# Four steps' k-v sums in one burst and five k-v buffers, with fewer output, statistics and mixing buffers

## The chip, the cores and the metric

One core of a Trainium2 chip runs the whole kernel. The metric is the device time of one execution in microseconds (us); the time before is the median of three runs.

## What is computed

`x` has 8 images of 256 channels and 128 x 128 positions. A group norm over 32 groups is followed by a linear-attention block with 16 heads of 16 channels, and its result is added to `x`. Cut to what matters:

```python
y = _gn(x)
qkv = einsum('bchw,oc->bhwo', y, w_qkv) + b_qkv
q, k, v = split(qkv.reshape(b, n, HEADS, -1), 3, axis=-1)
k = _layernorm(k, kln_w, kln_b)          # over the 16 channels of a head
v = _layernorm(v, vln_w, vln_b)
kv = einsum('bnhd,bnhe->bhde', k, v) / n # the k-v sums, over all positions
out = x + einsum('bnhd,bhde->bnhe', q, kv)
```

The k-v sums of an image must be complete before any of its output can be made. Since q is linear in `y`, the kernel folds the q weights, the k-v sums and the residual into one 256 x 256 mixing matrix per image, so that the output is that matrix times the normalised image.

## The kernel before

A **step** is 256 positions; an image has 64 steps (`ISTEPS`), the program 512 (`STEPS`). An image passes twice through TensorE (PE): in its own 64 steps it is normalised, split into two fp16 parts (high and low, kept in `ring` for 72 steps), and projected onto k and v; 69 steps later (`SHIFT`) the kept parts are multiplied by the mixing matrix. So while image b is projected, image b-1 is mixed. Every engine has its own instruction list, written as a loop over steps; the order inside a step is fixed by hand, and semaphores tie the lists together.

For one step s, by engine:

- PE, `project` (lines 641 to 654): 12 fp16 matmuls of 480 columns into `prod` (two steps deep). `mix` (674 to 687): six fp16 matmuls of 512 columns into `blend`. `accumulate` (656 to 672): 16 fp32 matmuls, which the trace records as 32, of 32 x 32 blocks into `acc`, where the k-v sums of an image grow.
- VectorE (DVE), `add_bias` (540 to 548): bias added, PSUM to the `kv` buffer; it waits until `accumulate` has emptied that buffer (`kv_done`). `sum_squares` (550 to 554), `invert` (556 to 558, of the step before), and the group-norm statistics of the next image's chunks (`chunk_stats`, 491 to 494), 64 chunks spread over 53 of the 64 steps.
- ScalarE (ACT): `normalise`, `squares`, `evacuate` (374 to 383, `blend` to an output buffer), `high`, `roots`, in this order.
- GpSimd (POOL): `sigmas` (292 to 300), `low` of a step two ahead, `scale_v` (302 to 307), which divides v by both deviations and lets `accumulate` go (`v_scaled`).
- SyncE (SP) issues all DMAs of the loop in one order: `load_unit` (two steps of x for the own pass, into `xa`), `load_chunk` (a chunk of the next image for the statistics, into `xs`), `store`.

Buffers: three each of `kv`, `xs` and output `o_sb`; two mixing matrices (`m_hi`, `m_lo` by image parity).

PE's list for a step is: mix, then (in some steps) the small matmuls of the image boundary, then `accumulate` of the step three earlier (`ACC`), then the two halves of `project`. At an image boundary (steps 1 to 4 of the next image) DVE reads the sums (`read_sums`), PE multiplies them with the q weights (`multiply_u`), ACT copies the product, PE makes the mixing matrix (`multiply_m`, which adds a diagonal matrix `d_mat` for the residual), DVE splits it into high and low (`split_m`), and PE and DVE make the output's shift (`multiply_shift`, `out_shift`). In step 10 `fold_rows` and in step 12 `fold` prepare the scale of the next mixing matrix, `d_mat` among it.

Of the kernel before, what the change touches and what calls it, by code (L numbers as in the profile page):

```python
# [8 lines left out]
J = D - 1  # L9
# [10 lines left out]
GT = 2  # L20
# [10 lines left out]
ACC = 3  # L31
RING = 72
FREE = 8
KVS = 3
XAS = 3
XSS = 3
OUTS = 3
# [24 lines left out]
def build(nc, x, w_qkv, b_qkv, kln_w, kln_b, vln_w, vln_b, consts, out):  # L62
# [7 lines left out]
    with ctx:  # L70
# [13 lines left out]
        sigma = sb("sigma", [P, KVS, GT, 2 * HEADS], fp32)  # L84
        sig_kv = sb("sig_kv", [P, KVS, GT, HEADS], fp32)
        inv_kv = sb("inv_kv", [P, KVS, GT, HEADS], fp32)
# [9 lines left out]
        d_mat = sb("d_mat", [P, 2, P], fp32)  # L96
        s_mat = sb("s_mat", [P, 2, P], fp32)
        u_mat = sb("u_mat", [P, 2, C + 1], fp32)
        m_hi = sb("m_hi", [P, 2, 2, HALVES, P], fp16)
        m_lo = sb("m_lo", [P, 2, 2, HALVES, P], fp16)  # L100
# [70 lines left out]
        stored = [sem(f"stored{i}") for i in range(OUTS)]  # L171
# [21 lines left out]
        s_ready = sem("s_ready")  # L193
        u_prod = sem("u_prod")
# [33 lines left out]

        def chunks(j):

            n = 2 * IUNITS
            return range(n * min(j, STATS_OVER) // STATS_OVER, n * min(j + 1, STATS_OVER) // STATS_OVER)

        @block.sync
        def _(sp):
# [17 lines left out]
            def store(k):  # L253
                b, u, half = k // ISTEPS, k % ISTEPS // 2, k % 2
                sp.wait_ge(evacuated, k + 1)
                sp.dma_start(out_v[b, :, half, u * UNIT:(u + 1) * UNIT], o_sb[:, k % OUTS, :])\
                  .then_inc(stored[k % OUTS], 16)
# [15 lines left out]
            for i in range(OUTS):  # L273
                sp.wait_ge(stored[i], 16 * len(range(i, STEPS, OUTS)))

        @block.gpsimd
        def _(pool):
# [14 lines left out]
            def sigmas(s):  # L292
                pool.wait_ge(sigma_ready, s + 1)
                i = s % KVS
                nc.gpsimd.tensor_tensor(kv[:, i, :, :, J], sigma[:, i, :, :],  # L295
                                        eps_h[:, None, :].to_broadcast([P, GT, 2 * HEADS]),
                                        ALU.add).then_inc(pool_sig, 1)
                pool.wait_ge(pool_sig, s + 1)
                nc.gpsimd.tensor_tensor(sig_kv[:, i, :, :], kv[:, i, :, 0:HEADS, J],
                                        kv[:, i, :, HEADS:, J], ALU.mult).then_inc(sig_kv_ready, 1)  # L300

            def scale_v(s):
                pool.wait_ge(inv_ready, s + 1)
                i = s % KVS
                v = kv[:, i, :, HEADS:, :]
                nc.gpsimd.tensor_tensor(v, v, inv_kv[:, i, :, :, None].to_broadcast([P, GT, HEADS, D]),  # L306
                                        ALU.mult).then_inc(v_scaled, 1)
# [12 lines left out]
        def _(act):  # L320
# [48 lines left out]
            def roots(s):  # L369
                act.wait_ge(summed, s + 1)  # L370
                t = sigma[:, s % KVS, :, :]
                nc.scalar.activation(t, t, ACT.Sqrt, scale=1.0 / (D - 1)).then_inc(sigma_ready, 1)  # L372

            def evacuate(k):
# [6 lines left out]
                nc.scalar.activation(o_sb[:, k % OUTS, :], blend[:, half, :], ACT.Identity,  # L381
# [38 lines left out]
        def _(dve):  # L420
# [112 lines left out]
            def fold(b):  # L533
                dve.wait_ge(fold_prod, b + 1)
                dve.tensor_tensor(l_sc[:, :, :], l_mat[:, :, :],
                                  small[:, 0:2 * P].rearrange("p (g c) -> p g c", g=2), ALU.mult)
# [13 lines left out]
            def sum_squares(s):  # L550
                dve.wait_ge(squared, s + 1)
                dve.tensor_reduce(sigma[:, s % KVS, :, :],  # L552
# [3 lines left out]
            def invert(s):  # L556
                dve.wait_ge(sig_kv_ready, s + 1)
                dve.reciprocal(inv_kv[:, s % KVS, :, :], sig_kv[:, s % KVS, :, :]).then_inc(inv_ready, 1)  # L558

            def read_sums(b):  # L560
                dve.wait_ge(kv_done, ISTEPS * (b + 1))
# [3 lines left out]
            def split_m(b):  # L565
                dve.wait_ge(m_prod, b + 1)
                hi = m_hi[:, b % 2, :, :, :].rearrange("p g a c -> p (g a c)")
                lo = m_lo[:, b % 2, :, :, :].rearrange("p g a c -> p (g a c)")
# [3 lines left out]
            def out_shift(b):  # L572
                i = b % 2
                dve.wait_ge(shift_prod, b + 1)
                own(dve.tensor_tensor(shift[:, i, :], small[:, 0:HALVES], total[:, i, :], ALU.mult))
# [7 lines left out]
            for w in range(STEPS + 4):  # L583
# [22 lines left out]
                if j == 2 and b >= 1:  # L606
                    split_m(b - 1)
                if j == 3 and b >= 1:
# [3 lines left out]
        def _(pe):  # L612
# [43 lines left out]
            def accumulate(s):  # L656
                pe.wait_ge(v_scaled, s + 1)
                if s % ISTEPS == 0 and s > 0:
                    pe.wait_ge(s_ready, s // ISTEPS)
                    pe.wait_ge(u_ready, 2 * (s // ISTEPS))  # L660
                i = s % KVS
                for t in range(GT):
                    for g in range(2):
                        for r in range(0, P, PACK):
                            h = 8 * g + r // D
                            ins = pe.matmul(acc[r:r + PACK, g * P + r:g * P + r + PACK],  # L666
                                            kv[:, i, t, h:h + PACK // D, :],
                                            kv[:, i, t, HEADS + h:HEADS + h + PACK // D, :],
                                            start=s % ISTEPS == 0 and t == 0 and g == 0,
                                            stop=s % ISTEPS == ISTEPS - 1 and t == GT - 1,  # L670
                                            skip_group_check=True)
                ins.then_inc(kv_done, 1)

            def mix(k):
# [6 lines left out]
                for a in range(HALVES):  # L681
                    hi, lo = ring[:, r:r + 2, 0, a, :], ring[:, r:r + 2, 1, a, :]
                    pe.matmul(blend[:, half, :], m_hi[:, b % 2, half, a, :], hi, start=a == 0, stop=False)  # L683
                    pe.matmul(blend[:, half, :], m_hi[:, b % 2, half, a, :], lo, start=False, stop=False)  # L684
                    ins = pe.matmul(blend[:, half, :], m_lo[:, b % 2, half, a, :], hi, start=False,  # L685
# [18 lines left out]
            def multiply_m(b):  # L704
                pe.wait_ge(u_ready, 2 * (b + 1))
                pe.wait_ge(folded, b + 1)
                for g in range(2):
                    for a in range(HALVES):
                        o = small[:, g * C + a * P:g * C + (a + 1) * P]
                        ins = pe.matmul(o, u_mat[:, g, a * P:(a + 1) * P], l_sc[:, g, :], start=True, stop=a != g)  # L710
                        if a == g:
                            ins = pe.matmul(o, ident[:, :], d_mat[:, g, :], start=False, stop=True)
                ins.then_inc(m_prod, 1)

            def multiply_shift(b):
                pe.wait_ge(m_ready, b + 1)
                for g in range(2):
                    ins = pe.matmul(small[:, g:g + 1], l_sc[:, g, :], u_mat[:, g, C:C + 1], start=True, stop=True)
# [4 lines left out]
            for s in range(STEPS + SHIFT):  # L723
# [19 lines left out]
                if s < STEPS:  # L743
                    project(s, 1)

# [48 lines left out]
```

## Time and profile before

| | us |
|---|---|
| median of three runs (2336.7 to 2337.57) | 2336.88 |
| the profiled execution | 2337.18 |
| its span | 2335.5 |
| PE busy | 2214.2 |
| DVE, ACT, POOL busy | 1675.6, 1633.2, 1426.1 |

The granted TensorE clock was 1.0 of the full 2.4 GHz over the whole span. A row of the timeline gives the start from the beginning of the span, the length, the engine, the line, what is written and read, and in brackets how long the engine stood idle before and what ended that. Matmuls overlap, so from one matmul to the next the starts count, not the lengths.

### The profile page before, as it was taken

How to read it: one execution, taken by the hardware profiler on the slowest of the kernel's cores; microseconds unless marked ns; L12 is line 12 of the kernel's file. 1: busy time of each engine (PE TensorE's matmuls, PEld its weight loads, DVE VectorE, ACT ScalarE, POOL GpSimd, SP SyncE). 2: the span in 40 equal slices, each digit the busy share in tenths (PEclk: the TensorE clock that was granted, in tenths of full speed). 3: DMA queues.
4: the chain of work that ended last, by engine and by line, in shares of the span. 5: the costliest groups of instructions: out<-in, count | busy, mean ns of one | idle time of the engine just before them, and what ended most of it. 6: DMA issues, size and time to landing. Idle time of an engine off the chain costs nothing.

```text
span 2335.5 us, 62603 instructions
## 1 busy us (share of the span) xinstructions
PE 2214.2 (95%) x25924; PEld 1084.7 (46%) x25924; DVE 1675.6 (72%) x2284; ACT 1633.2 (70%) x2588; POOL 1426.1 (61%) x2057
## 2 busy tenths in 40 slices
PE   2288899999999999999999999999999999999999
PEld 1144444444544445444544445444454445444444
DVE  3799987777787767777677777877677776666620
ACT  0267777777777777777777777777777777777755
POOL 0178876666666666666666666666666666666620
PEclk9999999999999999999999999999999999999999
DMA  8033326664566645665466645666456653333335
GB/s 311 23 91 98 119 65 194 203 202 152 173 199 204 208 145 179 200 199 186 150 201 198 211 154 173 197 203 203 150 178 204 204 182 127 115 126 128 119 132 197
DMA packets 206523, 391.32 MB, mean 168 GB/s; under 512 B 20640, under 2 KB 21920, under 8 KB 206240
## 3 DMA queue, kind: packets, MB, share of 16 engines
q1 hardware_dynamic: 203520, 385.95, 51.0%
q8 instruction: 204, 3.34, 0.6%
q10 hardware_dynamic: 2720, 1.38, 0.2%
q14 instruction: 79, 0.65, 0.1%
HBM read 253.04 MB, written 134.22 MB: 166 GB/s over the span
## 4 chain that ended last, share of the span: by engine, by line
PE 86%; DVE 8%; ACT 3%; DMA 1%; issue 1%; ACTq 1%; POOL 1%; POOLq 0%; DVEq 0%
PE prod L650 18%; PE prod L652 16%; PE prod L651 15%; PE blend L683 9%; PE blend L685 9%; PE blend L684 9%; PE acc L666 7%; DVE sigma L552 2%; DVE kv L544 2%; ACT sq L366 2%; DVE stats L433 1%; DMA ring<-in_L_conv_kln_b 1%; DVE stats L494 1%; PE prod L618 0%; ACTq L327 0%
## 5 line engine op out<-in xcount | busy, mean ns | idle before, releaser
L544 DVE TENSOR_TENSOR kv<-prod,bias 128x960 f32<-128x960 f32 x512 | 592.0, 1156 | 357.4 <-PE prod L652 357.1
L366 ACT ACTIVATE sq<-kv 128x960 f32<-128x960 f32 x512 | 514.9, 1006 | 434.8 <-DVE kv L544 427.1
L650 PE MATMUL prod<-w_hi,ring 128*128 128x480 f16 x2048 | 756.2, 369 | 4.2 <-POOL ring L290 4.2
L651 PE MATMUL prod<-w_lo,ring 128*128 128x480 f16 x2048 | 750.7, 367 | 0.0
L652 PE MATMUL prod<-w_hi,ring 128*128 128x480 f16 x2048 | 750.5, 366 | 0.0
L552 DVE TENSOR_REDUCE sigma<-sq 128x64 f32<-128x960 f32 x512 | 588.6, 1150 | 158.8 <-ACT sq L366 152.9
L306 POOL TENSOR_TENSOR kv<-kv,inv_kv 128x512 f32<-128x512 f32 x512 | 542.0, 1059 | 67.3 <-DVE inv_kv L558 41.5
L295 POOL TENSOR_TENSOR kv<-sigma,eps_h 128x64 f32<-128x64 f32 x512 | 166.4, 325 | 606.4 <-ACT sigma L372 606.4
L290 POOL TENSOR_TENSOR ring<-xa,ring 128x512 f16<-128x512 f32 x448 | 518.9, 1158 | 0.0
L381 ACT ACTIVATE o_sb<-blend,shift,out_scale 128x512 f32<-128x512 f32 x512 | 389.9, 762 | 38.5 <-PE blend L685 35.3
L683 PE MATMUL blend<-ring,m_hi 128*128 128x512 f16 x1024 | 388.1, 379 | 0.9 <-ACT o_sb L381 0.8
L684 PE MATMUL blend<-ring,m_hi 128*128 128x512 f16 x1024 | 388.1, 379 | 0.0
L685 PE MATMUL blend<-ring,m_lo 128*128 128x512 f16 x1024 | 388.1, 379 | 0.0
L351 ACT ACTIVATE xa<-xa,y_shift,y_scale 128x512 f32<-128x512 f32 x448 | 358.9, 801 | 16.9 <-DMA xa<-in_x 16.7
L652 PEld LDWEIGHTS prod<-w_hi,ring 128*128 128x128 f16 x2048 | 200.6, 98 | 215.4 <-issue 1.2
L650 PEld LDWEIGHTS prod<-w_hi,ring 128*128 128x128 f16 x2048 | 200.1, 98 | 186.2 <-POOL ring L290 4.3
L666 PEld LDWEIGHTS acc<-kv 128*32 128x32 f32 x16384 | 177.8, 112 | 233.4 <-issue 175.1
L494 DVE BATCH_NORM_STATS2 stats<-xs 128x6 f32<-128x512 f32 x448 | 281.1, 642 | 0.0
L360 ACT ACTIVATE ring<-xa 128x512 f16<-128x512 f32 x448 | 276.2, 617 | 0.0
L651 PEld LDWEIGHTS prod<-w_lo,ring 128*128 128x128 f16 x2048 | 201.1, 98 | 160.8 <-issue 1.0
L666 PE MATMUL acc<-kv 128*32 128x32 f32 x16384 | 234.8, 199 | 26.7 <-POOL kv L306 26.7
L372 ACT ACTIVATE sigma<-sigma 128x64 f32<-128x64 f32 x512 | 131.2, 256 | 105.6 <-DVE sigma L552 93.2
(101 smaller groups left out, 1043.3 us busy)
## 6 DMA issues: line engine op xcount, KB each, us to landing
out<-o_sb SPq DMA_DIRECT2D x512, 256.0 KB, 3.2
xs<-in_x SPq DMA_DIRECT2D x448, 256.0 KB, 3.1
xa<-in_x SPq DMA_DIRECT2D x224, 512.0 KB, 4.6
ring<-in_x SPq DMA_DIRECT2D x16, 1024.0 KB, 19.6
ring<-in_L_conv_w_qkv ACTq DMA_DIRECT2D x1, 768.0 KB, 17.5
ring<-in_tables ACTq DMA_DIRECT2D x1, 190.0 KB, 6.9
tab<-in_tables ACTq DMA_DIRECT2D x1, 128.0 KB, 3.5
ring<-in_L_conv_vln_w ACTq DMA_DIRECT2D x1, 128.0 KB, 25.8
```

What stands on the lines that cost most here:

```text
L290: nc.gpsimd.tensor_tensor(y_lo(s), step_x(s), y_hi(s), ALU.subtract).then_inc(split_ready, 1)
L306: nc.gpsimd.tensor_tensor(v, v, inv_kv[:, i, :, :, None].to_broadcast([P, GT, HEADS, D]), ALU.mult).then_inc(v_scaled, 1)
L366: nc.scalar.activation(sq[:, :].rearrange("p (t h j) -> p t h j", t=GT, j=J), kv[:, s % KVS, :, :, 0:J], ACT.Square).then_inc(squared, 1)
L544: dve.tensor_tensor(kv[:, s % KVS, :, :, 0:J], prod[:, 2 * (s % 2):2 * (s % 2) + 2, 0:KV].rearrange("p t (h j) -> p t h j", j=J), bias[:, ...
L552: dve.tensor_reduce(sigma[:, s % KVS, :, :], sq[:, :].rearrange("p (t h j) -> p t h j", t=GT, j=J), AX.X, ALU.add).then_inc(summed, 1)
L650: pe.matmul(o, hi, w_hi[:, a, :], start=a == 0, stop=False)
L651: pe.matmul(o, hi, w_lo[:, a, :], start=False, stop=False)
L652: ins = pe.matmul(o, lo, w_hi[:, a, :], start=False, stop=a == HALVES - 1)
L666: ins = pe.matmul(acc[r:r + PACK, g * P + r:g * P + r + PACK], kv[:, i, t, h:h + PACK // D, :], kv[:, i, t, HEADS + h:HEADS + h + PACK // ...
L683: pe.matmul(blend[:, half, :], m_hi[:, b % 2, half, a, :], hi, start=a == 0, stop=False)
L684: pe.matmul(blend[:, half, :], m_hi[:, b % 2, half, a, :], lo, start=False, stop=False)
L685: ins = pe.matmul(blend[:, half, :], m_lo[:, b % 2, half, a, :], hi, start=False, stop=a == HALVES - 1)
```

## The change

`accumulate` now takes four steps at once (`BATCH`). It stands at the end of PE's list for the steps 5, 9, 13, ..., behind `project`, and waits for the scaled v of the last of its four steps. There are five `kv` buffers, and `add_bias` waits for the burst that held the step five earlier. `sigma` and `sig_kv` keep three; the reciprocal is made in place. `d_mat` is gone: the diagonal is written into `s_mat` in step 2 of the next image, once the sums there have been used (`diagonal`, `d_ready`). There is one mixing matrix, so `split_m` moves to step 3 and waits for the last mixing with the old one. `multiply_shift` follows `multiply_m` at once and writes to `acc`. There are two output and two `xs` buffers; in the last image's output the `xs` buffers serve as output buffers too (`out_place`). SP loads a chunk one step ahead instead of two.

```diff
-ACC = 3
+ACC = 2
+BATCH = 4
-KVS = 3
+KVS = 5
+SIGS = 3
-XSS = 3
-OUTS = 3
+XSS = 2
+OUTS = 2
+LAST_OUTS = STEPS - ISTEPS
...
+        def out_place(k):
+            if k < LAST_OUTS:
+                return k % OUTS, k // OUTS
+            i = (k - LAST_OUTS) % (OUTS + XSS)
+            return i, (k - LAST_OUTS) // (OUTS + XSS) + (LAST_OUTS // OUTS if i < OUTS else 0)
+        def batches(n):
+            return (n + BATCH - 1) // BATCH
...
-                b, j = (s + 2) // ISTEPS, (s + 2) % ISTEPS
+                b, j = (s + 1) // ISTEPS, (s + 1) % ISTEPS
                 if b + 1 < B:
                     for c in chunks(j):
...
             def evacuate(k):
...
-                if k >= OUTS:
-                    act.wait_ge(stored[k % OUTS], 16 * (k // OUTS))
+                if k == LAST_OUTS:
+                    act.wait_ge(stats_done, 2 * IUNITS * B)
+                i, before = out_place(k)
+                if before:
+                    act.wait_ge(stored[i], 16 * before)
...
             def fold(b):
...
-                dve.tensor_scalar(d_mat[:, 0, :], ident[:, :], d_row[:, 0:1], None, ALU.mult)
-                dve.tensor_scalar(d_mat[:, 1, :], ident[:, :], d_row[:, 1:2], None, ALU.mult).then_inc(folded, 1)
+            def diagonal(b):
+                dve.wait_ge(u_prod, b + 1)
+                dve.tensor_scalar(s_mat[:, 0, :], ident[:, :], d_row[:, 0:1], None, ALU.mult)
+                dve.tensor_scalar(s_mat[:, 1, :], ident[:, :], d_row[:, 1:2], None, ALU.mult).then_inc(d_ready, 1)
             def add_bias(s):
                 if s >= KVS:
-                    dve.wait_ge(kv_done, s - KVS + 1)
+                    dve.wait_ge(kv_done, batches(s - KVS + 1))
...
             def split_m(b):
                 dve.wait_ge(m_prod, b + 1)
+                if b >= 1:
+                    dve.wait_ge(mixed, ISTEPS * b)
...
+                if j == 2 and b >= 1:
+                    diagonal(b - 1)
+                if j == 3 and b >= 1:
+                    split_m(b - 1)
...
                 if j == 2 and b >= 1:
-                    split_m(b - 1)
-                if j == 3 and b >= 1:
                     out_shift(b - 1)
...
-            def accumulate(s):
-                pe.wait_ge(v_scaled, s + 1)
-                if s % ISTEPS == 0 and s > 0:
-                    pe.wait_ge(s_ready, s // ISTEPS)
-                    pe.wait_ge(u_ready, 2 * (s // ISTEPS))
-                i = s % KVS
-                for t in range(GT):
...
+            def accumulate(first):
+                pe.wait_ge(v_scaled, first + BATCH)
+                if first % ISTEPS == 0 and first > 0:
+                    pe.wait_ge(s_ready, first // ISTEPS)
+                    pe.wait_ge(shift_ready, first // ISTEPS)
+                for s in range(first, first + BATCH):
+                    i = s % KVS
+                    for t in range(GT):
...
             def multiply_m(b):
                 pe.wait_ge(u_ready, 2 * (b + 1))
                 pe.wait_ge(folded, b + 1)
+                pe.wait_ge(d_ready, b + 1)
...
                 if 1 <= b <= B and j == 3:
                     multiply_m(b - 1)
-                if 1 <= b <= B and j == 4:
                     multiply_shift(b - 1)
-                if ACC <= s < STEPS + ACC:
-                    accumulate(s - ACC)
                 if s < STEPS:
                     project(s, 0)
...
+                if s < STEPS + ACC and (s - ACC) % BATCH == BATCH - 1 and s > ACC:
+                    accumulate(s - ACC - BATCH + 1)
```

What this does to the order on PE in an ordinary pair of steps (`blend` is mixing, `acc` accumulating, `prod` projecting; line numbers of the two kernels differ). Before, every step:

```order
L685 MATMUL blend<-ring,m_lo 128x512
L666 MATMUL acc<-kv 32x32 [waits v_scaled]
L666 MATMUL acc<-kv 32x32 x15
L650 MATMUL prod<-w_hi,ring 128x480 [waits biased,split_ready]
L651 MATMUL prod<-w_lo,ring 128x480
```

Now, every fourth step, between its last projection and the next mixing:

```order
L680 MATMUL prod<-w_lo,ring 128x480
L681 MATMUL prod<-w_hi,ring 128x480
L697 MATMUL acc<-kv 32x32 [waits v_scaled]
L697 MATMUL acc<-kv 32x32 x63
L714 MATMUL blend<-ring,m_hi 128x512 [waits evacuated]
```

The accumulation went from in front of each step's projection to behind every fourth one, with four times the matmuls.

DVE at the image boundary, steps 2 and 3 (`sigma<-sq` is the sum of squares that ends a step, `stats<-xs` a chunk's statistics). Before:

```order
L544 TENSOR_TENSOR kv<-prod,bias 128x64x15 [waits projected,kv_done]
L558 RECIPROCAL inv_kv<-sig_kv 128x32 [waits sig_kv_ready]
L494 BN_STATS stats<-xs 128x6 [waits xs_in1]
L552 TENSOR_REDUCE sigma<-sq 128x64 [waits squared]
L569 TENSOR_SCALAR m_hi<-small 128x512 [waits m_prod]
L570 SCALAR_TENSOR_TENSOR m_lo<-small,m_hi 128x512 [waits dve_step]
L544 TENSOR_TENSOR kv<-prod,bias 128x64x15 [waits projected,kv_done]
L558 RECIPROCAL inv_kv<-sig_kv 128x32 [waits sig_kv_ready]
L494 BN_STATS stats<-xs 128x6 [waits xs_in2]
L552 TENSOR_REDUCE sigma<-sq 128x64 [waits squared]
```

Now:

```order
L569 TENSOR_TENSOR kv<-prod,bias 128x64x15 [waits projected,kv_done]
L583 RECIPROCAL sig_kv<-sig_kv 128x32 [waits sig_kv_ready]
L562 TENSOR_SCALAR s_mat<-ident,d_row 128x128 [waits u_prod]
L563 TENSOR_SCALAR s_mat<-ident,d_row 128x128
L516 BN_STATS stats<-xs 128x6 [waits xs_in0]
L577 TENSOR_REDUCE sigma<-sq 128x64 [waits squared]
L602 TENSOR_TENSOR shift<-acc,total 128x2 [waits shift_prod]
L603 TENSOR_TENSOR shift<-shift,gmean 128x2 [waits dve_step]
L569 TENSOR_TENSOR kv<-prod,bias 128x64x15 [waits projected,kv_done]
L583 RECIPROCAL sig_kv<-sig_kv 128x32 [waits sig_kv_ready]
L596 TENSOR_SCALAR m_hi<-small 128x512 [waits mixed,m_prod]
L597 SCALAR_TENSOR_TENSOR m_lo<-small,m_hi 128x512 [waits dve_step]
```

The diagonal came into step 2 ahead of its sum of squares, the split went from the end of step 2 into step 3 ahead of that step's sum of squares, and the shift from step 3 to the end of step 2.

## Rows read from the trace of the kernel before

**Rows 1.** The page: busy us (share of the span) and instructions of each engine.

```profile
PE 2214.2 (95%) x25924; PEld 1084.7 (46%) x25924; DVE 1675.6 (72%) x2284; ACT 1633.2 (70%) x2588; POOL 1426.1 (61%) x2057
```

**Rows 2.** Windows: stretch, us; busy us (instructions) of each engine; clock, DMA.

```profile
107.50:218.00 110.50, 95.81 (x1349) 46.05 (x1347) 105.50 (x143) 78.57 (x126) 85.20 (x124) 1.00 0.31 90
...
600.00:2238.00 1638.00, 1638.00 (x19372) 803.69 (x19370) 1200.26 (x1599) 1208.83 (x1925) 1064.92 (x1530) 1.00 0.54 174
```

**Rows 3.** Timeline of TensorE, steps 269 to 271: start us, length us, instruction.

```profile
1202.37 0.38 PE L683 MATMUL blend<-ring,m_hi 128*128 128x512 f16 x1
...
1203.44 0.38 PE L685 MATMUL blend<-ring,m_lo 128*128 128x512 f16 x1
...
1204.14 0.38 PE L650 MATMUL prod<-w_hi,ring 128*128 128x480 f16 x1
...
1207.97 0.46 PE L666 MATMUL acc<-kv 128*32 128x32 f32 x32
...
1212.19 0.46 PE L666 MATMUL acc<-kv 128*32 128x32 f32 x32
```

**Rows 4.** Timeline, the same burst: records begun by 1203.90, by 1204.00.

```profile
1203.75 0.33 PE L666 MATMUL acc<-kv 128*32 128x32 f32 x16
...
1203.75 0.44 PE L666 MATMUL acc<-kv 128*32 128x32 f32 x29
```

**Rows 5.** Timeline of the engines, step 269.

```profile
1202.64 1.16 DVE L544 TENSOR_TENSOR kv<-prod,bias 128x960 f32<-128x960 f32 x1 [0.28 <-PE prod L652]
...
1204.74 0.76 ACT L381 ACTIVATE o_sb<-blend,shift,out_scale 128x512 f32<-128x512 f32 x1
...
1207.05 1.16 POOL L290 TENSOR_TENSOR ring<-xa,ring 128x512 f16<-128x512 f32 x1
...
1208.35 1.06 POOL L306 TENSOR_TENSOR kv<-kv,inv_kv 128x512 f32<-128x512 f32 x1
```

**Rows 6.** Timeline, first image: adds of steps 16, 33, 48; scaling of step 32.

```profile
164.62 1.15 DVE L544 TENSOR_TENSOR kv<-prod,bias 128x960 f32<-128x960 f32 x1
...
221.59 1.15 DVE L544 TENSOR_TENSOR kv<-prod,bias 128x960 f32<-128x960 f32 x1
...
223.81 1.07 POOL L306 TENSOR_TENSOR kv<-kv,inv_kv 128x512 f32<-128x512 f32 x1
...
271.99 1.15 DVE L544 TENSOR_TENSOR kv<-prod,bias 128x960 f32<-128x960 f32 x1
```

**Rows 7.** Timeline of TensorE and VectorE, steps 256 to 268.

```profile
1149.77 0.46 PE L666 MATMUL acc<-kv 128*32 128x32 f32 x32
...
1150.31 0.42 DVE L562 TENSOR_TENSOR s_mat<-acc,tab 128x256 f32<-128x256 f32 x1 [0.23 <-PE acc L666]
...
1158.11 0.69 DVE L570 SCALAR_TENSOR_TENSOR m_lo<-small,m_hi 128x512 f16<-128x512 f32 x1
...
1198.42 1.16 DVE L544 TENSOR_TENSOR kv<-prod,bias 128x960 f32<-128x960 f32 x1 [0.60 <-PE prod L652]
...
1199.75 0.63 DVE L494 BATCH_NORM_STATS2 stats<-xs 128x6 f32<-128x512 f32 x1
...
1200.62 0.48 DVE L537 TENSOR_SCALAR d_mat<-ident,d_row 128x128 f32<-128x128 f32 x1
...
1201.03 0.28 DVE L538 TENSOR_SCALAR d_mat<-ident,d_row 128x128 f32<-128x128 f32 x1
```

**Rows 8.** Timeline of VectorE: adds of steps 266, 267 (10, 11 of image 4).

```profile
1189.53 1.16 DVE L544 TENSOR_TENSOR kv<-prod,bias 128x960 f32<-128x960 f32 x1 [0.61 <-PE prod L652]
...
1194.44 1.15 DVE L544 TENSOR_TENSOR kv<-prod,bias 128x960 f32<-128x960 f32 x1
```

**Rows 9.** DMA issues of SyncE in step 269; page: stores, median us to landing.

```profile
1204.63 0.33 SPq L250 DMA_DIRECT2D xs<-in_x  x1
...
1205.01 0.43 SPq L256 DMA_DIRECT2D out<-o_sb  x1
...
out<-o_sb SPq DMA_DIRECT2D x512, 256.0 KB, 3.2
```

More of the change, by code:

```diff
@@ L170, in build @@
         xs_in = [sem(f"xs_in{i}") for i in range(XSS)]
-        stored = [sem(f"stored{i}") for i in range(OUTS)]
+        stored = [sem(f"stored{i}") for i in range(OUTS + XSS)]
         stats_done = sem("stats_done")
@@ L193, in build @@
         s_ready = sem("s_ready")
+        d_ready = sem("d_ready")
         u_prod = sem("u_prod")
@@ L272, in _ @@
                     store(s - SHIFT)
-            for i in range(OUTS):
-                sp.wait_ge(stored[i], 16 * len(range(i, STEPS, OUTS)))
+            for k in range(STEPS - OUTS - XSS, STEPS):
+                i, before = out_place(k)
+                sp.wait_ge(stored[i], 16 * (before + 1))
         @block.gpsimd
@@ L377, in evacuate @@
                     act.wait_ge(shift_ready, b + 1)
-                if k >= OUTS:
-                    act.wait_ge(stored[k % OUTS], 16 * (k // OUTS))
+                if k == LAST_OUTS:
+                    act.wait_ge(stats_done, 2 * IUNITS * B)
+                i, before = out_place(k)
+                if before:
+                    act.wait_ge(stored[i], 16 * before)
                 act.wait_ge(mixed, k + 1)
-                nc.scalar.activation(o_sb[:, k % OUTS, :], blend[:, half, :], ACT.Identity,
+                nc.scalar.activation(out_at(k), blend[:, half, :], ACT.Identity,
                                      scale=out_scale[:, b % 2, half:half + 1],
@@ L574, in out_shift @@
                 dve.wait_ge(shift_prod, b + 1)
-                own(dve.tensor_tensor(shift[:, i, :], small[:, 0:HALVES], total[:, i, :], ALU.mult))
+                own(dve.tensor_tensor(shift[:, i, :], acc[:, 2 * P + 2:2 * P + 4], total[:, i, :], ALU.mult))
                 dve.tensor_tensor(shift[:, i, :], shift[:, i, :], gmean[:, i, :], ALU.add).then_inc(shift_ready, 1)
@@ L654, in project @@
                     ins.then_inc(projected, 1)
-            def accumulate(s):
-                pe.wait_ge(v_scaled, s + 1)
-                if s % ISTEPS == 0 and s > 0:
-                    pe.wait_ge(s_ready, s // ISTEPS)
-                    pe.wait_ge(u_ready, 2 * (s // ISTEPS))
-                i = s % KVS
-                for t in range(GT):
[L663 to L671, printed above, removed]
+            def accumulate(first):
[6 more added lines that the diff above has]
+                    for t in range(GT):
+                        for g in range(2):
+                            for r in range(0, P, PACK):
+                                h = 8 * g + r // D
+                                ins = pe.matmul(acc[r:r + PACK, g * P + r:g * P + r + PACK],
+                                                kv[:, i, t, h:h + PACK // D, :],
+                                                kv[:, i, t, HEADS + h:HEADS + h + PACK // D, :],
+                                                start=s % ISTEPS == 0 and t == 0 and g == 0,
+                                                stop=s % ISTEPS == ISTEPS - 1 and t == GT - 1,
+                                                skip_group_check=True)
                 ins.then_inc(kv_done, 1)
@@ L682, in mix @@
                     hi, lo = ring[:, r:r + 2, 0, a, :], ring[:, r:r + 2, 1, a, :]
[L683 to L685 removed]
+                    pe.matmul(blend[:, half, :], m_hi[:, half, a, :], hi, start=a == 0, stop=False)
+                    pe.matmul(blend[:, half, :], m_hi[:, half, a, :], lo, start=False, stop=False)
+                    ins = pe.matmul(blend[:, half, :], m_lo[:, half, a, :], hi, start=False,
                                     stop=a == HALVES - 1)
```

43 lines of the change are left out of this document (22 added, 21 removed).

## The prediction, made before the changed kernel ran

> **What bounds the kernel now.** I read the busy times first, then busy times by stage, then single steps in order of time. TensorE (PE) is busy 95% of the span [rows 1], but that is a mean over stages with different limits. Two of them [rows 2]: in the first image's 64 steps, which begin at 107.5 us behind the set-up, PE is busy only 96 of 110.5 us and VectorE (DVE) 105.5; from 600 to 2238 us PE is busy in all 1638 us and every other engine at most three quarters. Behind that lies a tail in which PE only mixes the last image.
>
> In the long stage one step lasts 4.22 us from one accumulation to the next [rows 3], and PE's rows in it follow each other without a gap, so here PE's own work sets the time. Of it I need the price of the accumulation. From the start of the last mixing matmul (1203.44) to the first projection matmul (1204.14) pass 0.70 us; a mixing matmul's own slot is (1203.44 - 1202.37)/5 = 0.21 us; so 32 small fp32 matmuls cost 0.49 us. How much of that is matmuls? Two narrow looks at the same burst [rows 4] count 16 started by 1203.90 and 29 by 1204.00: 13 in 0.10 us, 7.7 ns each. 32 of them are 0.25 us. The other **0.24 us is paid once per burst**, before its first matmul and after its last one.
>
> In the first image PE waits. DVE's additions come every (271.99 - 164.62)/32 = 3.36 us [rows 6] behind a loop over DVE and ScalarE (ACT): add, square, sum, next add.
>
> **The change, part by part.**
>
> *Bursts.* Four accumulations of 0.49 become one of 0.24 + 4 x 0.25 = 1.24 us: 0.72 us less in four steps. PE sets the time of the steps 69 to 511, into which 111 bursts fall: **-80 us**. The trace never shows more than 32 of these matmuls in a row. Bounds for the saved share: nothing (it recurs with each step's matmuls) to 0.24 us; I take the upper end, since the pace inside the burst is even and the extra lies at its two edges.
>
> *The later accumulation needs the last of its four steps in time.* The burst for steps 4k to 4k+3 stands behind the projections of step 4k+5, and waits for step 4k+3's scaled v. Today a step's add starts at 1202.64; GpSimd (POOL) has the low part of a later step out at 1208.21, and the scaled v could follow 1.06 later, at 1209.27 (it came at 1209.41, since the reciprocal stands behind the next add) [rows 5]: 6.63 us after the add. The add starts 0.27 after PE's next operation (1202.37 [rows 3]). PE now reaches the burst two steps without accumulation later, 2 x (4.22 - 0.49) = 7.46, plus 0.1 at its edge. So of today's 2.78 us of room (1209.41 to 1212.19 [rows 3, 5]) **0.6 us** are left: 7.56 against 0.27 + 6.63 + 0.05. A plain step doesn't stall. A step that is late by more than 0.6 us at 4k+3 does.
>
> *Buffers come free in fours.* With five k-v buffers the add of step 4k+5 waits for the burst. The burst's semaphore comes 0.46 + 96 x 0.0077 = 1.20 us after its first matmul, and a waiting DVE starts 0.08 us later (1150.23 to 1150.31 [rows 7]). In the long stage DVE, started late, still has 3.73 us to its next add and needs 3.36: no cost. In the first image it stands in the critical loop: a step's scaled v ends at 224.88, 3.29 us after the following step's add [rows 6], the burst starts 0.05 us later, so the next add but one comes 3.29 + 0.05 + 1.20 + 0.08 = 4.62 us after that add, not 3.36. Sixteen bursts (adds of the steps 5, 9, ..., 65) lose 1.26 us each: **+20 us**. Bounds: 0 (if DVE could catch up) and 20; I take the upper end, since everything on DVE stands behind the add.
>
> *Between images.* The diagonal matrices move from a step where DVE had time to the step before the mixing matrix is multiplied, and `multiply_m` now waits for them (`d_ready`). PE arrives there one mixing (1.29) after the projections; DVE's add starts 0.27 after them, add and reciprocal take 1.33 (1198.42 to 1199.75), the two operations 0.69 (1200.62 to 1201.31 [rows 7]), a wake-up 0.07: 2.36. PE stalls 1.07 us. Then the split of the mixing matrix (twice 0.69) now lies in step 3 of the image, ahead of that step's sum: its scaled v is 1.1 us late (0.3 of the split falls into DVE's wait for the squares), over the 0.6: 0.5 us. And step 10 with its seven small operations takes DVE 4.91 us (1189.53 to 1194.44 [rows 8]) against PE's 3.73: step 11, again a 4k+3, is 1.2 late: 0.6 us. Sum 2.2 us, seven images: **+15 us**. Bounds 0 to 25. The shift matmuls only move. One mixing matrix: the split waits for the last mixing with the old one, which ends before DVE gets there.
>
> *Two output and two statistics buffers.* The queue on SP issues loads and stores in one order; a chunk's load waits for the statistics of the chunk two before, and the store behind it waits too. The step of rows 5 shows it: the load goes out at 1204.63, 2.0 us after the add, the store 0.4 later, and a store lands after 3.2 us in the median [rows 9], at 5.6 us. By the counts of chunks (64 over 53 steps) SP is held so in about 22 of 53 steps. ACT now wants that buffer one step and 2.1 us later (1204.74 against 1202.64 [rows 5]), 3.73 + 2.1 = 5.8 after the add. In time by 0.2 us, and 0.6 us more may be lost. Only a landing much slower than the median costs: I take a quarter of the 40 bursts concerned at 1 us, **+10 us**, bounds 0 and 40.
>
> *Tail.* The last burst, then the sums, the products and a split that must wait for the last mixing with the old matrix lie in series: the burst is 0.75 longer there and the split's 1.4 lie open, while four store buffers in the last image can give something back: **+1 us**, bounds 0 and 3. Two operations (0.69 [rows 7]) leave the first image's loop: -0.6.
>
> Sum: -80 + 20 + 15 + 10 + 1 - 0.6 = -34.6, from the profiled execution's 2337.18 (0.3 over the median of the runs): 2302.6. I shade it by 3 us, because the 0.6 us of room is a difference of long sums and can only cost: **2306 us**, own range 2288 to 2328.
>
> **A rule against it.** The first image's steps put 44 matmul records through PE in 3.36 us, so rows bound PE's supply of instructions only to 76 ns each; that 32 of them come at 7.7 ns could be a filled queue. The Trainium skill, TensorE: Matmul & The Clock Gate, section Back-to-back issue gap, says that with hardware decode off the sequencer spends about 62 ns per matmul, which binds where the array's work is shorter. By that page a burst's 64 instructions would take about 4 us instead of 1.0 (an estimate from its figure), and 128 bursts some 380 us more. No run here shows a longer burst.
>
> **Rivals.**
> 1. *No new stalls.* d_ready and late steps hide, stores land in time: -80 + 20 = 2277; 2280 with the tail. For it: the plain step has room. Against: the two waits between images are worked out from durations that don't change.
> 2. *The room is not there* (slower). Place: PE in front of each burst, waiting for step 4k+3's scaled v. Without the 10 us for late stores the sum leaves 45 us of gain, 0.4 us per burst: the sign turns when that step is late by 1.0 us at every burst. If each is as late as step 11 (1.2 to 1.4, stall 0.7): 111 x 0.7 = 78, 2292 + 78 = 2370 us. For it: two output buffers make ACT late, and ACT's root stands behind its evacuation. Against: such a delay needs slow landings in every fourth step.
> 3. *Supply of instructions binds.* At the bound of 76 ns, 96 more matmuls lose 6.6 us in each of 128 bursts: 3150 us; 3.3 ns more per matmul already eat the gain (35 us over 111 x 96). Against: nothing in a burst of 32 shows a slower second half.
> 4. *It doesn't do what it says*: the 0.24 us recur. No -80: 2382 us.
>
> **How the numbers follow.** Forecast 0.63, rival 1 0.20, rival 2 0.09, rival 3 0.04, rival 4 0.04. The likeliest is the forecast: 2306. From 2276 to 2332 the range leaves out the rivals 2 to 4 and a little of the first. A difference of 0.2% (4.7 us) is about what a measurement can tell: 2332.2 to 2341.6 counts as the same. Faster: the first two, less the forecast's upper tail, 0.80; same 0.05; slower 0.15.
>
> **What would show it.** A burst of 128 records lasting about 1.2 us with the same pace at its end; steps of 3.73, 3.73, 3.73 and 4.97 us in the long stage; DVE's add waiting for the burst every fourth step of the first image, its steps 3.68 us in the mean; `multiply_m` waiting about 1 us for the diagonal; waits of ACT for stores of tenths. Wrong it is if PE waits for scaled v at most bursts of the long stage, if a burst lasts 2 us or more, or if the first image doesn't get longer.

## The result, and the profile after

The changed kernel takes **2306.09 us** (median; 2304.14 to 2307.94), the kernel before, beside it, 2336.99: a ratio of 0.9867 (95% interval 0.985 to 0.9884): **1.3% faster**, with the interval clear of 1, though by the record's coarser mark of 2% the two count as the same. The profiled execution took 2304.24 us with a span of 2302.5, that is 33 us less than before. The forecast was 2306. The sum came out, but two of its terms were off by some 10 us each, in opposite directions.

The stage in which PE sets the time, first. Windows of the changed kernel (columns as in [rows 2]):

```profile
107.50:220.00 112.50, 89.84 (x1268) 44.45 (x1267) 98.94 (x134) 74.43 (x120) 80.73 (x118) 0.97 0.30 86
...
600.00:2205.00 1605.00, 1591.30 (x19478) 809.01 (x19479) 1211.45 (x1610) 1220.85 (x1944) 1071.60 (x1546) 1.00 0.57 180
2205.00:2302.50 97.50, 92.48 (x524) 43.30 (x514) 2.61 (x7) 52.75 (x69) 0.00 (x0) 0.98 0.48 181
```

In the long stage PE now idles 13.7 of 1605 us, where it was busy throughout before [rows 2]. In the first image it is busy 80% of the time instead of 87%, and DVE 88% instead of 95%: both wait there.

A burst of the long stage, from PE's timeline, first whole and then in three narrow looks that count the records begun by 1111.40, 1111.60 and 1112.00:

```profile
1110.91 0.37 PE L681 MATMUL prod<-w_hi,ring 128*128 128x480 f16 x1
1111.20 1.30 PE L697 MATMUL acc<-kv 128*32 128x32 f32 x128
1112.43 0.39 PE L714 MATMUL blend<-ring,m_hi 128*128 128x512 f16 x1
...
1111.20 0.39 PE L697 MATMUL acc<-kv 128*32 128x32 f32 x23
...
1111.20 0.58 PE L697 MATMUL acc<-kv 128*32 128x32 f32 x44
...
1111.20 0.98 PE L697 MATMUL acc<-kv 128*32 128x32 f32 x92
```

From the last projection matmul to the first mixing matmul pass 1.52 us; less a projection matmul's slot of 0.20, the burst costs **1.32 us**, not 1.24. The end of it is slower than its start: from 1111.60 to 1112.00 there come 48 records, 8.3 ns each, where the burst of 32 showed 7.7 [rows 4]. Over all bursts of the stage the first 36 or so come at 7.9 ns (four in 31.7 ns), then there is a hitch of 0.03 us, and from there on they come at 8.3 (four in 33.3 ns), evenly to the last.

DVE's adds in the first image and in the long stage, and the scaled v in front of the long stage's next burst:

```profile
166.34 1.15 DVE L569 TENSOR_TENSOR kv<-prod,bias 128x960 f32<-128x960 f32 x1
...
171.01 1.16 DVE L569 TENSOR_TENSOR kv<-prod,bias 128x960 f32<-128x960 f32 x1 [1.30 <-PE acc L697]
...
174.32 1.15 DVE L569 TENSOR_TENSOR kv<-prod,bias 128x960 f32<-128x960 f32 x1
...
1112.54 1.16 DVE L569 TENSOR_TENSOR kv<-prod,bias 128x960 f32<-128x960 f32 x1 [1.46 <-PE acc L697]
...
1116.44 1.16 DVE L569 TENSOR_TENSOR kv<-prod,bias 128x960 f32<-128x960 f32 x1 [0.52 <-PE prod L681]
...
1120.16 1.16 DVE L569 TENSOR_TENSOR kv<-prod,bias 128x960 f32<-128x960 f32 x1 [0.34 <-PE prod L681]
...
1125.69 1.06 POOL L325 TENSOR_TENSOR kv<-kv,sig_kv 128x512 f32<-128x512 f32 x1
...
1127.44 1.30 PE L697 MATMUL acc<-kv 128*32 128x32 f32 x128
```

In the first image the add behind a burst comes 4.67 us after the one before it (171.01 - 166.34), against 3.36 [rows 6] and 4.62 forecast. In the long stage the same wait costs nothing, since behind it DVE waits for PE again (0.52, 0.34). The scaled v ends at 1126.75, 0.69 us ahead of the burst: the room that the prediction put at 0.6.

What PE waits for from 345 to 2195 us, the three largest of the changed kernel's waits (us in total, times, longest); before, PE had no wait at all in this stage:

```profile
PE acc L697 <- POOL kv L325: 6.7, 15, 1.7
PE small L742 <- DVE s_mat L563: 6.3, 7, 2.0
PE prod L681 <- issue: 1.6, 1, 1.6
```

Fifteen bursts wait for scaled v, twelve of them at the two steps that the prediction named: in front of the burst of steps 0 to 3 of an image (it starts 0.36 us later than otherwise in five images, 1.0 at the first boundary) and of steps 8 to 11 (0.41 in six). The longest wait, 1.7 us, is that of the first image's last burst. `multiply_m` waits for the diagonal seven times: 2.0 us in the first case, 0.68 in five others, 0.99 in one. The third row is a single stop that waits for nothing the profile shows; e5 tells what it is.

With the start of the span to the first add as set-up, each image from the add of its step 0 to that of the next (the last one to its step 63), and what is left as tail, the executions that were profiled compare as follows (us, read from the timelines):

| | first image | second | third to seventh, median | last | tail |
|---|---|---|---|---|---|
| before | 219.1 | 270.2 | 273.7 | 269.2 | 100.9 |
| changed | 237.6 | 264.8 | 265.5 | 260.3 | 104.0 |
| e1, single bursts | 217.9 | 274.3 | 274.3 | 269.5 | 101.5 |
| e2, bursts of two | 219.8 | 266.6 | 269.2 | 263.8 | 103.4 |
| e3, the same, more buffers | 219.8 | 266.6 | 269.4 | 263.8 | 101.8 |
| e4, first image single | 217.9 | 263.6 | 265.3 | 260.3 | 103.6 |
| e6, and diagonal last | 217.9 | 261.9 | 265.1 | 259.5 | 103.9 |

The first image loses 18.5 us and each later one gains 5 to 9.

### The profile page after: what moved, and what is told of

Its sections match the earlier page's. It is cut to its first block, busy times and chain, and to the rows that moved or that the text cites. A ratio compares the mean times of both kernels' runs of the same rounds, so it can differ in the third digit from the quotient of the medians.

```text
span 2302.5 us, 62609 instructions
## 1 busy us (share of the span) xinstructions
PE 2140.3 (93%) x25924; PEld 1083.8 (47%) x25924; DVE 1677.3 (73%) x2284; ACT 1634.0 (71%) x2588; POOL 1422.3 (62%) x2057
## 4 chain that ended last, share of the span: by engine, by line
PE 78%; DVE 11%; POOL 4%; ACT 3%; issue 2%; DMA 2%; ACTq 1%; SPq 0%; POOLq 0%; DVEq 0%
PE prod L679 14%; PE prod L681 14%; PE prod L680 14%; PE blend L714 9%; PE blend L715 9%; PE blend L716 9%; PE acc L697 7%; DVE kv L569 4%; DVE sigma L577 3%; ACT sq L385 2%; POOL ring L309 2%; POOL kv L325 1%; DVE stats L455 1%; DMA ring<-in_L_conv_kln_b 1%; DMA xa<-in_x 1%
## 5 line engine op out<-in xcount | busy, mean ns | idle before, releaser
L325 POOL TENSOR_TENSOR kv<-kv,sig_kv 128x512 f32<-128x512 f32 x512 | 543.7, 1062 | 102.1 <-DVE sig_kv L583 100.9
L403 ACT ACTIVATE o_sb<-blend,shift,out_scale 128x512 f32<-128x512 f32 x480 | 366.5, 764 | 42.4 <-PE blend L716 26.9
L697 PE MATMUL acc<-kv 128*32 128x32 f32 x16384 | 166.7, 199 | 35.0 <-POOL kv L325 34.8
L697 PEld LDWEIGHTS acc<-kv 128*32 128x32 f32 x16384 | 152.5, 109 | 88.2 <-POOL kv L325 61.2
## 6 DMA issues: line engine op xcount, KB each, us to landing
ring<-in_x SPq DMA_DIRECT2D x16, 1024.0 KB, 19.7
```

The source lines that it names most:

```text
L325: nc.gpsimd.tensor_tensor(v, v, sig_kv[:, s % SIGS, :, :, None].to_broadcast([P, GT, HEADS, D]), ALU.mult).then_inc(v_scaled, 1)
```

## The experiments

The theory to be tested: a burst pays its fixed cost once, which is the whole gain; the first image loses because its add waits for the burst; between images the late diagonal and two late steps stall PE; the smaller buffers cost next to nothing.

**e1: single bursts.** A list gives the size of every burst, and `kv_done` is counted by it:

```diff
-BATCH = 4
+SIZES = [1] * ISTEPS + ([4] + [1] * (ISTEPS - 4)) * (B - 1)
+FIRSTS = [sum(SIZES[:i]) for i in range(len(SIZES))]
+BURST_AT = {f + n - 1 + ACC: (f, n) for f, n in zip(FIRSTS, SIZES)}
...
-            return (n + BATCH - 1) // BATCH
+            return sum(f < n for f in FIRSTS)
...
-                if s < STEPS + ACC and (s - ACC) % BATCH == BATCH - 1 and s > ACC:
-                    accumulate(s - ACC - BATCH + 1)
+                if s in BURST_AT:
+                    accumulate(*BURST_AT[s])
```

> The changed kernel with every accumulation a burst of its own again (only the first of each later image still takes four steps); five k-v buffers, two output buffers, one mixing matrix and everything else stay. Theory (a burst costs about 0.24 us beside its matmuls, so the bursts are where the gain came from): the first image goes back from 237.6 to about 219 us, the later images lose 15 x 0.65 us each and are free of the 0.6 us of late steps, about 274 us each: 2344 us (2338 to 2351), slower than the kernel before by the waits for the diagonal and the tail. Rival (the gain came from the order of PE's list and the moved work, not from the size of the burst): the later images stay at 265 us, 2288 us.

Measured: 2345.43 us, ratio 1.0036 (1.0023 to 1.0049) to the kernel before. The first image is back at 217.9, the later ones at 274.3. All of the gain belongs to the size of the burst; what else the change does costs some 8 us.

**e2: bursts of two**, `SIZES = [2] * (STEPS // 2)`.

> All bursts two steps long, the rest as in the changed kernel. Theory: two of four fixed costs of 0.24 us are saved, so each later image gains 16 x 0.48 = 7.7 us on one with single bursts, about 266 us, and the first image's add no longer waits (its buffer was emptied a step earlier), 219 us: 2295 us (2288 to 2303), faster than the bursts of four. Rival (the gain grows only with long bursts): images of 270 us or more, above 2310 us. Rival (the first image was longer for another reason, the buffers on SP or the clock): it stays near 237 us and the total near 2313 us.

Measured: 2309.1 us (ratio 0.9883, 0.9866 to 0.9899). The first image is right, the total misses by 14 us and lies just under the first rival's 2310: the later images take 269.2, not 266. The timelines of e1 and e2 say why. PE, a burst of one step in e1:

```profile
1110.34 0.37 PE L684 MATMUL prod<-w_hi,ring 128*128 128x480 f16 x1
1110.63 0.46 PE L700 MATMUL acc<-kv 128*32 128x32 f32 x32
1111.02 0.39 PE L717 MATMUL blend<-ring,m_hi 128*128 128x512 f16 x1
```

and of two steps in e2:

```profile
1110.61 0.37 PE L684 MATMUL prod<-w_hi,ring 128*128 128x480 f16 x1
1110.91 0.76 PE L700 MATMUL acc<-kv 128*32 128x32 f32 x64
1111.61 0.39 PE L717 MATMUL blend<-ring,m_hi 128*128 128x512 f16 x1
```

The median from projection to mixing over all bursts of the long stage is 0.686, 0.992 and 1.524 us for one, two and four steps. The second step adds 0.306, the third and the fourth 0.266 each, and not the 0.25 of the prediction. Bursts of two so save 2 x (2 x 0.486 - 0.792) = 0.36 us in four steps, where I had 0.48; bursts of four 4 x 0.486 - 1.324 = 0.62, where I had 0.72. The second step pays for the hitch and for the slower pace behind it, so pairs get less than their share.

**e3: three output and three statistics buffers again**, beside bursts of two and four k-v buffers:

```diff
-KVS = 5
+KVS = 4
-XSS = 2
-OUTS = 2
+XSS = 3
+OUTS = 3
...
-                b, j = (s + 1) // ISTEPS, (s + 1) % ISTEPS
+                b, j = (s + 2) // ISTEPS, (s + 2) % ISTEPS
```

> As the kernel with bursts of two, but four k-v buffers instead of five, and with the room this gives three output and three statistics buffers again, chunks loaded two steps ahead. Theory (two output and two statistics buffers cost about 1 us in all): within 3 us of the kernel with bursts of two. Rival (the term of the prediction, 10 us, was right and shows up hidden in other waits): 8 to 12 us faster than that kernel.

Measured: 2307.09 us (ratio 0.9873, 0.9858 to 0.9888), 2.0 less than e2 with intervals that overlap; the images of the table agree within 0.2 us. In e2 ACT and DVE wait for these buffers 22 times, 15.6 us together; in e3 not once:

```profile
ACT o_sb L406 <- DMA out<-o_sb: 10.2, 12, 1.5
DVE stats L519 <- DMA xs<-in_x: 5.4, 10, 1.4
```

These waits lie beside PE's work. Of the profiled executions only the tails differ by more (103.4 and 101.8 us; granted clock from 2205 to 2305 us 0.98 in e2, 1.00 in e3). So the buffers cost 2 us at most at bursts of two; at bursts of four their cost was not measured by itself.

**e4: the first image in single bursts, the later ones in fours**, `SIZES = [1] * ISTEPS + [4] * ((STEPS - ISTEPS) // 4)`.

> Bursts of one step in the first image, of four in the later ones, the rest as in the changed kernel. Theory (the first image's add waited for the burst): the first image takes about 219 us instead of 237.6, the later ones stay at 265: 2287 us (2283 to 2291). If the spells of half clock in the first image come from PE's idle time there, they go too. Rival (the first image lost its time to the two output and statistics buffers or to the clock): 235 us, about 2304 us.

Measured: **2285.04 us**, ratio 0.9778 (0.9763 to 0.9792). The first image is back at 217.9, with the same two output and statistics buffers, and the others stay as in the changed kernel. So the first image's loss was the add's wait for the burst, with at most 3.4 us of it by way of the clock, as the last section shows.

**e5: every accumulation matmul twice.**

```diff
-                            for r in range(0, P, PACK):
+                            for r in [r for r in range(0, P, PACK) for _ in range(2)]:
```

> The changed kernel with each of the accumulation's matmuls issued twice in a row, so a burst has 256 records instead of 128; the k-v sums come out twice as large, and with them what the output takes from them. Theory (behind the first 36 or so, records come every 8.33 ns for as long as the burst lasts): a burst is 128 x 0.00833 = 1.07 us longer; 111 bursts in the stage that PE sets and 16 in the first image: 2306 + 119 + 17 = 2442 us (2432 to 2452). Rival 1 (the 7.7 ns of the prediction's rows are the pace and the slower part is a hitch): 7.9 ns each, 2435 us, and the second half of a burst as fast as its first 32. Rival 2 (the supply of instructions gives out further on): the pace falls within the burst; at 62 ns for the last 128, over 3200 us.

Measured: 2864.16 us, a single execution. The supply of instructions gives out, as in rival 2, though not at its figure of 62 ns each. A burst of e5, and the only one of twelve from 900 to 1150 us that ran through:

```profile
1081.25 2.45 PE L697 MATMUL acc<-kv 128*32 128x32 f32 x230
1085.76 0.47 PE L697 MATMUL acc<-kv 128*32 128x32 f32 x26 [2.06 <-issue]
...
1107.05 2.73 PE L697 MATMUL acc<-kv 128*32 128x32 f32 x256 [0.28 <-POOL kv L325]
1109.71 0.39 PE L714 MATMUL blend<-ring,m_hi 128*128 128x512 f16 x1
```

In the first of them the records run on, 230 in some 2.4 us, and then nothing comes for 2.06 us while PE waits for nothing that the profile shows. PE's waits in e5:

```profile
PE acc L697 <- issue: 267.1, 119, 4.2
```

That is 2.2 us in 119 of 128 bursts. The DMA queue that loads instructions, in the changed kernel:

```profile
q8 instruction: 204, 3.34, 0.6%
```

and in e5:

```profile
q8 instruction: 332, 5.44, 0.7%
```

128 more loads of 16 KB (2.10 MB / 128) serve 16384 more matmul records and as many weight loads: one more load per burst, 256 instructions each. The gap comes at a different record each time (the 134th to the 255th), and PE goes on 2.2 to 3.1 us after such a load has begun, 2.4 in the median. The load of the burst that ran through had begun 1.3 us ahead of it. **The burst outran the loading of its own code.** The same shows, rarely, with bursts of 128, a little behind the burst, as in the changed kernel in the long stage:

```profile
1878.17 0.37 PE L680 MATMUL prod<-w_lo,ring 128*128 128x480 f16 x1
1880.15 0.36 PE L681 MATMUL prod<-w_hi,ring 128*128 128x480 f16 x1 [1.61 <-issue]
```

Here too a load had begun 2.4 us before PE went on. That image took 267.2 us, the second to the sixth 264.8 to 265.7. No burst of one or two steps was followed by such a stop. The Trainium skill, Runtime: NRT & Kernel Launch, section Instruction fetch mechanics, says that instructions come in blocks of 16 KiB (256 of them) and that crossing a block is mostly hidden: the trace agrees on the block; with 128 records the loading is hidden nearly every time, with 256 it costs 2 us a time. The records themselves are slower than the 8.33 ns expected: the burst that ran through took 2.66 us to the next mixing (1109.71 - 1107.05), where one of 128 took 1.23 (1112.43 - 1111.20), so 128 more records cost 1.43 us and not 1.07. By that burst (an estimate) 127 bursts lose 182 us, with the 267 us of gaps 449 of the 558; some 110 are left. Stretches at half clock can be 92 of them at most (mean granted clock 0.968 over 2862 us), and later steps that come late lie in the rest; I didn't separate them.

**e6: the diagonal last**, on e4:

```diff
             def multiply_m(b):
...
-                pe.wait_ge(d_ready, b + 1)
                 for g in range(2):
                     for a in range(HALVES):
-                        o = small[:, g * C + a * P:g * C + (a + 1) * P]
-                        ins = pe.matmul(o, u_mat[:, g, a * P:(a + 1) * P], l_sc[:, g, :], start=True, stop=a != g)
-                        if a == g:
-                            ins = pe.matmul(o, ident[:, :], s_mat[:, g, :], start=False, stop=True)
+                        pe.matmul(small[:, g * C + a * P:g * C + (a + 1) * P], u_mat[:, g, a * P:(a + 1) * P],
+                                  l_sc[:, g, :], start=g == 0 and a == 0, stop=a != g, skip_group_check=True)
+            def add_diagonal(b):
+                pe.wait_ge(d_ready, b + 1)
+                for g in range(2):
+                    ins = pe.matmul(small[:, g * (C + P):g * (C + P) + P], ident[:, :], s_mat[:, g, :],
+                                    start=False, stop=True, skip_group_check=True)
...
                     multiply_shift(b - 1)
+                    add_diagonal(b - 1)
```

> As the kernel with bursts of one step in the first image and of four later (2285 us), but PE waits for the diagonal only behind the four products and the two shift products that don't need it. Theory (d_ready alone holds PE there, 6.3 us in seven images and 2.0 behind it): about 6 us less, 2279 us (2277 to 2281). Rival (the wait only moves to the split and the first mixing with the new matrix): 2284 us or more.

Measured: **2277.66 us**, ratio 0.9747 (0.9733 to 0.976), the fastest version of this study. Of 6.3 us of waiting this is left, in e6:

```profile
PE small L749 <- DVE s_mat L566: 0.6, 1, 0.6
```

**e7: bursts that don't end with a late step**, on e4: `SIZES = [1] * ISTEPS + ([2] + [4] * (ISTEPS // 4 - 1) + [2]) * (B - 1)`.

> As the kernel with bursts of one in the first image, but each later image has bursts of 2, fifteen times 4, and 2, so that no burst ends with the late steps 3 and 11. Theory (PE's stalls of 0.36 and 0.41 us come from those two steps): 5.2 us of stalls go, seven more bursts cost 7 x 0.26 = 1.8: 2282 us (2280 to 2284). Rival (the lateness is carried on to the next burst): the stalls stay, 2287 us.

Measured: 2292.85 us (ratio 0.9811, 0.9798 to 0.9825), 8 us slower than e4 and above both forecasts. In the profiled execution 5.1 us (2.6 in e4) are stops for code, as above. The stalls at the old places are gone, but the burst of steps 2 to 5, which now stands behind step 7, waits up to 2.1 us. DVE, ACT and PE of e7 around one of them:

```profile
614.48 0.69 DVE L519 BATCH_NORM_STATS2 stats<-xs 128x6 f32<-128x512 f32 x1 [0.51 <-DMA xs<-in_x]
...
618.30 0.81 ACT L373 ACTIVATE xa<-xa,y_shift,y_scale 128x512 f32<-128x512 f32 x1 [1.63 <-DMA xa<-in_x]
618.97 0.69 DVE L519 BATCH_NORM_STATS2 stats<-xs 128x6 f32<-128x512 f32 x1 [1.14 <-DMA xs<-in_x]
...
624.45 1.62 PE L700 MATMUL acc<-kv 128*32 128x32 f32 x128 [2.07 <-POOL kv L328]
```

Step 4 takes two chunks of statistics. With two buffers the load of the next chunk waits for the first of them, and DVE waits 1.14 us for it in step 5. ACT waits 1.63 us there for the step's own x (`xa`), and DVE's sum then still waits 0.38 us for ACT's squares, so the late x holds this step longer than the late chunk. In e4 the burst's pause behind step 5 lets both engines catch up. That the pause is what covers the late loads, and that two statistics buffers are what makes them late, is read from the two traces, not tested. Behind this wait the granted clock fell as well (0.86 from 620 to 632 us).

**e8: both.**

> Both at once: the diagonal last, and bursts of 2, fifteen times 4, and 2 behind a first image of single bursts. Theory: the two gains add up, 2276 us (2273 to 2279). Rival (they remove the same stall in front of the first burst of an image): 2279 us or more.

Measured: 2281.83 us (ratio 0.9769, 0.9755 to 0.9782), above its range, as the rival had it. It is 11 us less than e7, so the diagonal's gain is there, and 4 us more than e6, so part of e7's loss is too: the two changes don't simply add up.

**e9: the late steps eased where they arise**, on e6:

```diff
-FOLD = 10
+FOLD = 8
...
-                    for c in chunks(j):
+                    for c in chunks(j) if j != 3 else ():
                         chunk_stats(b + 1, c)
...
                     sum_squares(w)
+                if j == 3 and b + 1 < B:
+                    for c in chunks(j):
+                        chunk_stats(b + 1, c)
```

> As the kernel with single bursts in the first image, bursts of four later and the diagonal last (2277.7 us), with the two late steps eased where they arise: the rows of the next scale are prepared in step 8 instead of 10, so that the late step is 9, behind which a burst's pause comes anyway, and step 3's chunk statistics stand behind its sum of squares instead of ahead of it (0.6 us earlier for the sum). Theory (the stalls of 0.36 and 0.41 us come from DVE's work in those two steps): 2.4 + 2.5 us of stalls go, 2273 us (2271 to 2276). Rival (as with the shifted bursts, DVE's or the chunk loads' lateness turns up in a later step): 2277 us or more.

Measured: 2279.56 us (ratio 0.9748, 0.9735 to 0.9762): no different from e6. The rival holds: PE's stalls in front of the later images' bursts fall by 2.6 us, but in the first image the add of step 5 is 1.9 us later than in e6 and stays so, 0.6 since the chunk now stands in front of the next add, the rest since step 3's chunk frees its buffer later and a load waits for that:

```profile
DVE stats L519 <- DMA xs<-in_x: 1.4, 1, 1.4
```

Stops for code, 3.8 us in the profiled execution against 1.7 in e6's, take back most of those 2.6 us.

## Why the prediction was right, term by term

| term | forecast | measured in the changed kernel |
|---|---|---|
| bursts, 111 in PE's stage | -80 | -69 (111 x 0.62) |
| first image's add waits | +20 | +19.7 (against e4) |
| two operations out of the first image's loop | -0.6 | -1.2 (e4 against before, with whatever else the change does there) |
| between images | +15 | +11.6 (6.3 diagonal, 2.8 and 2.5 late steps) |
| two output and statistics buffers | +10 | 2 at most (e3, at bursts of two) |
| tail | +1 | +3.1 |
| stops for code behind the first image | none | +1.9 |
| sum | -34.6 | -33.9, or up to 2 more; the span: -33.0 |

- **Bursts.** The mechanism is shown by e1, e2 and the changed kernel. Mis-sized was the step "32 of them are 0.25 us": read from one burst of 32, it holds for the first 36 records; behind them each costs 8.3 ns instead of 7.7, and the change of pace itself 0.03 us. Over four steps 0.10 us is lost, 11 us in all. The prediction took the upper end of its bound with the reason that the pace inside the burst was even; a burst of 32 could not show that. Why the pace falls there no run shows, so this is no proof of rival 3; its tipping point, 3.3 ns more per matmul, was not reached (0.6 ns). The 62 ns per matmul that the prediction weighs, from the Trainium skill, TensorE: Matmul & The Clock Gate, section Back-to-back issue gap, are not what these records show: the 64 matmuls of a burst, 128 records, start within 1.10 us.
- **First image.** The wait for the burst is shown by e4: without it the image takes 217.9 us, 19.7 less. The add behind a burst comes after 4.67 us against the forecast's 4.62.
- **Room of 0.6 us.** 0.69 in the row above. Rival 2 needed every burst to be late by 1.0; some 15 were late, most by about 0.4.
- **Between images.** Places right; the diagonal's wait is 0.68 us in most images, where the working gave 1.07, and the late steps cost 0.36 and 0.41, where it gave 0.5 and 0.6. e6 shows that the diagonal's wait lies on the path: moving it gave 7 us.
- **Buffers.** Mis-sized: "a quarter of the 40 bursts concerned at 1 us". ACT did wait more for stores (15.1 us in 17 waits, 3.2 in 3 before), but beside PE's work. e7 and e9 show that the cover is thin, and where it ends.
- **Code loading**, no term of the sum: 2.8 us of stops in the profiled execution, 1.9 of them behind the first image.
- **Tail.** It has both the longer last burst and a stretch at less than full clock (0.98 from 2205 us on), which the forecast didn't have. No run separates them; e2 and e3, alike in their bursts though not in their buffers, have tails of 103.4 us with such a stretch and 101.8 without.

The mechanisms were right, but that the forecast hit the time within 0.1 us is luck: the overestimate of the gain from bursts (11 us) and that of the buffers' cost (8 or more) cancelled, both inside the bounds that were given. The 3 us of shade were put on for the room of 0.6 us, which plain steps did not use up; the sum without them, 2302.6, is 3.5 us under the median.

## What to carry to other kernels

Take fixed costs together only where the engine that pays them is the bound: in the first image, where a loop over other engines was, the same burst cost 19.7 us, and giving each stage its own burst size won 21 us more. Measure the price of a burst at two sizes before multiplying it out, since a short one shows only its fast start. When a wait is moved behind work that doesn't need it, as the diagonal was, it can vanish for free; when a late step is merely moved, ask what the step that was hit had been covering.

## What was not expected of the hardware

**A cliff in the supply of instructions.** Bursts of 256 matmul records ran dry in 119 of 128 cases, for 2.2 us; behind bursts of 128 PE stopped three to five times in a profiled execution (the changed kernel, e4 and e6 to e9), for 0.2 to 1.9 us; in the kernel before, e1, e2 and e3 it did not stop so at all. So in e5 PE, with small matmuls in a row, was bound by the loading of its own code, which the waits show only as "issue". These stops take 1.7 to 5.1 us in the versions with bursts of four, so part of the few us between otherwise like versions may be that. What decides which loads come late no run shows.

**The clock fell after short waits.** Before, the granted clock was 1.0 throughout. In the changed kernel a stretch of the first image shows 0.86, another 0.83; in e4, whose first image has no waits for bursts, it is 1.00 again (windows, columns as above; the third row is e4's):

```profile
140.00:150.00 10.00, 7.12 (x31) 3.58 (x30) 9.74 (x19) 5.65 (x9) 5.45 (x9) 0.86 0.25 79
...
180.00:190.00 10.00, 7.94 (x154) 4.40 (x155) 7.68 (x11) 5.31 (x10) 6.45 (x9) 0.83 0.31 86
...
107.50:220.00 112.50, 98.72 (x1393) 47.44 (x1391) 107.41 (x145) 81.07 (x130) 87.86 (x128) 1.00 0.32 90
```

PE's timeline in the first stretch, on either side of a wait for DVE, and the wait in the second:

```profile
143.97 0.37 PE L681 MATMUL prod<-w_hi,ring 128*128 128x480 f16 x1
147.21 1.22 PE L723 MATMUL small<-s_mat,tab 128*128 128x128 f32 x4 [2.88 <-DVE s_mat L553]
148.22 0.61 PE L679 MATMUL prod<-w_hi,ring 128*128 128x480 f16 x1
148.62 0.61 PE L680 MATMUL prod<-w_lo,ring 128*128 128x480 f16 x1
...
184.59 1.91 PE L697 MATMUL acc<-kv 128*32 128x32 f32 x128 [2.06 <-POOL kv L325]
```

PE stood idle for 2.88 us, and behind it a projection matmul comes every 0.40 us instead of every 0.20: 1.2 GHz in place of 2.4. In the second stretch the clock fell behind an idle time of 2.06 us, and the burst took 1.91 us instead of 1.30. Not every such wait does it: in e7 one of 2.07 us was followed by half clock, another of 2.10 us, at 1158 us, was not (granted 1.00 from 1155 to 1167 us). What this cost in the first image has a bound: the granted clock there was 0.97 over 112.5 us, so 3.4 us at most of the 19.7 that e4 gets back are clock.
